# Rotary queries and keys of the second attention: halves rotated together, then moved by transfers

## The diff under test

- Query and key projections of a head no longer come out as one tile each. The weight columns are sorted when the chunks are split, so that one tile holds the first halves (rows 0 to 63 of the query on partitions 0 to 63, of the key on 64 to 127) and the other tile the second halves.
- VectorE rotates both together, with full 128-partition operations: four multiplications and two additions per head (before, in rounds with a scan: four operations on 64 partitions, two multiplications and two additions; in the last round the additions were GpSimd's).
- Four transfers of 64 x 512 float32 (128 KB each) per head, on SyncE's queue, bring the rotated halves into the query and key tiles; the scores wait for them.
- The chunk loads on the same queue are placed between these transfers, by the step of the last use of the slot.
- Sine rows get their sign, and the two biases their halves, when the weights are staged.

```diff
+def last_use(chunk):
+    kind, i, s = chunk
+    return {"v": G2 * i + G2 - 2, "qk": 2 * i, "wo": s + 2 if s < STEPS - 1 else s}.get(kind, STEPS)
...
+            def raw_part(m, i, n):
+                raw = raw_at(m)
+                if CHUNKS[mine[m]][0] != "qk":
+                    return raw[:, CH // n * i:CH // n * (i + 1)]
+                z, j = divmod(i, n // 2)
+                k = 2 * KC // (n // 2)
+                return raw.rearrange("p (h c z d) -> p z h c d", c=2, z=2, d=P // 2)[:, z, k * j:k * (j + 1)]
...                         (pair_part is the same for the bf16 side, with z ahead of c)
+                    def rope_move(h):
+                        for i in range(2):
+                            sp.wait_ge(s_["a_free"], a_pos["qk", h, i] + 1)
+                            if h >= 2 and i == 0:
+                                sp.wait_ge(s_["b_full"], 2 * (h - 1))
+                            for w in range(2):
+                                half = P // 2
+                                sp.dma_start(qr[half * i:half * (i + 1), h % 2, w],
+                                             rp[half * w:half * (w + 1), i]).then_inc(s_["rope_q"], 16)
...
-                        for n in range(PRE, CHUNK_AT["w1", 2]):
+                        for n in range(PRE, NRING):
                             load_chunk(n)
+                        for s in range(STEPS):
+                            if s < H2:
+                                rope_move(s)
+                            for n in range(NRING, CHUNK_AT["w1", 2]):
+                                if last_use(CHUNKS[n - NRING]) == s:
+                                    load_chunk(n)
...
                     def scores(h):
-                        if by_pool:
-                            pe.wait_ge(s_["rope_f"], len(by_pool) * (h + 1))
-                        for w in by_dve:
-                            pe.wait_ge(s_["a_free"], a_pos["qk", h, w] + 1)
+                        pe.wait_ge(s_["rope_q"], 64 * (h + 1))
...
-                                nc.tensor.matmul(split_bank(n), identf[:], raw_at(m)[:, c], start=True, stop=False)
-                                nc.tensor.matmul(split_bank(n), negb, pair[:, m % NPAIR, 0, c], start=False,
+                                nc.tensor.matmul(as_part(m, split_bank(n)), identf[:], raw_part(m, q, KC), start=True, stop=False)
+                                nc.tensor.matmul(as_part(m, split_bank(n)), negb, pair_part(m, 0, q, KC), start=False,
                                                  stop=True).then_inc(s_["pe_split"], 1)
...
-                        nc.scalar.activation(pair[:, m % NPAIR, 0], raw_at(m), ACT.Copy).then_inc(s_["ch_hi"], 1)
+                        if CHUNKS[mine[m]][0] == "qk":
+                            nc.scalar.activation(pair_part(m, 0, 0, 2), raw_part(m, 0, 2), ACT.Copy).then_inc(*own.one())
+                            nc.scalar.activation(pair_part(m, 0, 1, 2), raw_part(m, 1, 2), ACT.Copy).then_inc(s_["ch_hi"], 1)
+                        else:
+                            nc.scalar.activation(pair[:, m % NPAIR, 0], raw_at(m), ACT.Copy).then_inc(s_["ch_hi"], 1)
...
-                                nc.gpsimd.tensor_tensor(halves(qr[:, s % 2, w]), halves(rp[:, w]), rother[w],
-                                                        ALU.add).then_inc(s_["rope_f"], 1)
...
-                    def rope_in(s, w):      (see above)
+                    def rope(s):
+                        srcs = [PS[:, a_bank[Af.n + i]] for i in range(2)]
+                        bias = [bqk[:, i, s:s + 1] for i in range(2)]
+                        if s:
+                            dve.wait_ge(s_["a_free"], a_pos["qk", s - 1, 1] + 1)
+                        for i in range(2):
+                            dve.wait_ge(s_["a_full"], Af.n + i + 1)
+                            nc.vector.scalar_tensor_tensor(sines[1 - i], srcs[i], bias[i], ropet[:, 1], ALU.add,
                                                            ALU.mult).then_inc(*own.one())
+                        for i in range(2):
+                            nc.vector.scalar_tensor_tensor(srcs[i], srcs[i], bias[i], ropet[:, 0], ALU.add,
                                                            ALU.mult).then_inc(*own.one())
                             dve.wait_ge(*own.now())
+                            if s and i == 0:
+                                dve.wait_ge(s_["rope_q"], 64 * s)
+                            nc.vector.tensor_tensor(rp[:, i], srcs[i], sines[i],
+                                                    ALU.add if i else ALU.subtract).then_inc(*Af.one())
```

More of the change, by code:

```diff
@@ L187 @@
 NUNIT = NU * DS
-POOL_ROPE = ()
 SCAN_BESIDE = [[]] + [list(range(NU * _s, NU * (_s + 1))) for _s in range(DS)]
@@ L211 @@
 q_part q_rest q_parts m_parts ones pv1 on_hi on_lo z_silu gated cx_hi cx_lo pad_zero conv_done
-u_done sp_log delta_done du_done da_done bx_done prod_done y_acc rope_in rope_f rope_hi
+u_done sp_log delta_done du_done da_done bx_done prod_done y_acc rope_q rope_hi
 rope_lo nmax2 exp2 sum_inv p_norm o_hi o_lo router_in router_exp comb hm_hi hm_lo x_added dve_own
@@ L252, in build @@
         causb = sb("causb", [P, P], BF16)
+        bqk = sb("bqk", [P, 2, H2])
         par = sb("par", [P, NPAR])
@@ L372, in halves @@
             return a.rearrange("p (a n) -> p a n", a=2)
-        rother = (halves(rtmp), halves(turned_in))
+        sines = (rtmp, turned_in)
         pf_off = ((0, P, 3 * P, 6 * P), (more0 + 3 * P, 14 * P, more0, 10 * P))
@@ L444, in run, with pair_part, as_part @@
             dl_out, du_out = (mem_first.dl, mem_first.du) if alone else (mem_later.dl, mem_later.du)
+            def raw_part(m, i, n):
[5 more added lines that the diff above has]
+                return raw.rearrange("p (h c z d) -> p z h c d", c=2, z=2, d=P // 2)[:, z, k * j:k * (j + 1)]
+            def pair_part(m, half, i, n):
+                to = pair[:, m % NPAIR, half]
+                if CHUNKS[mine[m]][0] != "qk":
+                    return to[:, CH // n * i:CH // n * (i + 1)]
+                z, j = divmod(i, n // 2)
+                k = 2 * KC // (n // 2)
+                return to.rearrange("p (h z c d) -> p z h c d", c=2, z=2, d=P // 2)[:, z, k * j:k * (j + 1)]
+            def as_part(m, a):
+                return a if CHUNKS[mine[m]][0] != "qk" else a.rearrange("p (h c d) -> p h c d", c=2, d=P // 2)
             mine = list(range(NCH_ALONE)) if alone else list(range(NCH_ALONE, NCH)) if first else []
             fxt = ht if alone or first else htx
-            by_pool = POOL_ROPE if scan_beside else (0, 1)
-            by_dve = [w for w in range(2) if w not in by_pool]
             spa = spa_alone if alone else spa_later
@@ L979, in split @@
                             for q in range(KC):
-                                n, c = KC * m + q, slice(D * q, D * (q + 1))
+                                n = KC * m + q
                                 if n >= len(SPLIT_BANKS):
                                     pe.wait_ge(s_["pe_lo"], n + 1 - len(SPLIT_BANKS))
-                                nc.tensor.matmul(split_bank(n), identf[:], raw_at(m)[:, c], start=True, stop=False)
-                                nc.tensor.matmul(split_bank(n), negb, pair[:, m % NPAIR, 0, c], start=False,
+                                nc.tensor.matmul(as_part(m, split_bank(n)), identf[:], raw_part(m, q, KC), start=True, stop=False)
+                                nc.tensor.matmul(as_part(m, split_bank(n)), negb, pair_part(m, 0, q, KC), start=False,
                                                  stop=True).then_inc(s_["pe_split"], 1)
@@ L1231, in chunk_lo @@
                             act.wait_ge(s_["pe_split"], n + 1)
-                            nc.scalar.activation(pair[:, m % NPAIR, 1, D * q:D * (q + 1)], split_bank(n),
+                            nc.scalar.activation(pair_part(m, 1, q, KC), as_part(m, split_bank(n)),
                                                  ACT.Copy).then_inc(s_["pe_lo"], 1)
@@ L1358, in _ @@
                         nc.scalar.activation(causb[:], causf, ACT.Copy).then_inc(*own.one())
-                        nc.scalar.activation(ropet[:], ropet[:], ACT.Copy, scale=SCALE2 ** 0.5).then_inc(*own.one())
+                        nc.scalar.activation(ropet[:, 0], ropet[:, 0], ACT.Copy, scale=SCALE2 ** 0.5).then_inc(*own.one())
+                        half = P // 2
+                        for z, c in ((0, SCALE2 ** 0.5), (half, -SCALE2 ** 0.5)):
+                            sine = ropet[z:z + half, 1]
+                            nc.scalar.activation(sine, sine, ACT.Copy, scale=c).then_inc(*own.one())
+                        for i in range(2):
+                            for c, name in enumerate(("bq2", "bk2")):
+                                nc.scalar.activation(bqk[half * c:half * (c + 1), i],
+                                                     col(name, 0, H2)[half * i:half * (i + 1)],
```

(16 more changed lines are left out.)

## The program it belongs to

```python
def _rotate_half(x):
    x1, x2 = jnp.split(x, 2, axis=-1)
    return jnp.concatenate((-x2, x1), axis=-1)

q = (h @ wq + bq).reshape(b, s, H, HD).transpose(0, 2, 1, 3)   # H = 16, HD = 128
k = (h @ wk + bk).reshape(b, s, H, HD).transpose(0, 2, 1, 3)
q = q * cos + _rotate_half(q) * sin
k = k * cos + _rotate_half(k) * sin
scores = jnp.einsum('bhqd,bhkd->bhqk', q, k) / math.sqrt(HD)   # then causal mask, softmax, values
```

## Baseline

| What | Value |
|---|---|
| Time, median of 3 runs | 2682.27 us (2680.32 to 2683.39) |
| The profiled execution: its time / its span | 2678.82 us / 2676.9 us |
| Busy over the span: TensorE (PE) | 2225.4 us (83%) |
| VectorE (DVE) | 1842.8 us (69%) |
| ScalarE (ACT) | 1322.8 us (49%) |
| GpSimd (POOL) | 1056.9 us (39%) |
| Mean granted TensorE clock, share of 2.4 GHz | 0.905 |
| DMA, mean over the span | 89 GB/s |

### Profiler output for the unedited kernel

One profiled execution on the slowest core, in us unless ns is written; L12 is line 12 of the kernel. 1 busy time (PEld: TensorE's weight loads), 2 busy tenths in 40 slices (PEclk: granted clock), 3 DMA queues, 4 the chain that ended last, 5 costly groups with the idle time before them and its releaser, 6 DMA issues. The chain is left out here.

```text
span 2676.9 us, 28385 instructions
## 1 busy us (share of the span) xinstructions
PE 2225.4 (83%) x9976; PEld 999.0 (37%) x9976; DVE 1842.8 (69%) x2613; ACT 1322.8 (49%) x2269; POOL 1056.9 (39%) x500
## 2 busy tenths in 40 slices
PE   3467566799978888899987888899987888899989
PEld 1222112355543223445543223345543223455544
DVE  5678885899974654899974663899974663544431
ACT  6445554565552555565552455465552455243431
POOL 2677871476632011376633011376643011211121
PEclk7777768899998999899998999899998999899989
DMA  5585521422214102322215102222215002211111
GB/s 203 175 224 198 184 72 32 176 81 95 95 53 84 45 17 79 119 95 86 87 59 98 44 9 84 100 98 95 95 56 105 33 13 87 91 48 64 63 60 64
DMA packets 74366, 238.48 MB, mean 89 GB/s; under 512 B 10912, under 2 KB 27808, under 8 KB 55024
## 3 DMA queue, kind: packets, MB, share of 16 engines
q1 hardware_dynamic: 48880, 152.76, 19.0%
q10 hardware_dynamic: 25344, 83.90, 9.4%
HBM read 190.35 MB, written 41.68 MB: 87 GB/s over the span
## 5 line engine op out<-in xcount | busy, mean ns | idle before, releaser
L2142 DVE TENSOR_REDUCE nm<-PS 128x1 f32<-128x512 f32 x512 | 333.1, 681 | 201.7 <-PE PS L1024 200.4
L1622 POOL TENSOR_TENSOR ys<-ys,region 128x1024 f32<-128x1024 f32 x128 | 340.6, 2662 | 256.0 <-DVE region L1843 256.0
L1633 POOL TENSOR_TENSOR region<-region 128x1024 f32<-128x1024 f32 x128 | 375.5, 2935 | 70.9 <-DVE region L1825 33.2
L1516 ACT ACTIVATE region<-PS 128x1024 f32<-128x1024 f32 x256 | 257.9, 1022 | 234.8 <-PE PS L1035 230.7
L414 PE MATMUL PS<-ht,pair 128*128 128x512 bf16 x768 | 302.9, 394 | 76.5 <-PEq L431 25.5
L415 PE MATMUL PS<-ht,pair 128*128 128x512 bf16 x768 | 301.6, 393 | 0.0
L416 PE MATMUL PS<-ht,pair 128*128 128x512 bf16 x768 | 301.0, 392 | 0.0
L1024 PE MATMUL PS<-region 96*128 96x512 bf16 x512 | 215.2, 428 | 84.5 <-DVE nm L2142 82.3
L1839 DVE TENSOR_TENSOR_SCAN region<-region 128x1024 f32<-128x1024 f32 x96 | 273.7, 2851 | 0.7 <-POOL region L1633 0.7
L1035 PE MATMUL PS<-region 99*128 99x512 bf16 x512 | 204.9, 421 | 38.3 <-ACT region L1516 36.7
L1293 ACT ACTIVATE region<-PS 128x512 f32<-128x512 f32 (+1 forms) x192 | 100.8, 525 | 224.6 <-PE PS L783 219.1
(11 more groups left out here) (230 smaller groups left out, 4185.7 us busy)
## 6 DMA issues: line engine op xcount, KB each, us to landing
pair<-pair_d SPq DMA_DIRECT2D x96, 1024.0 KB, 4.9
region<-xd_d ACTq DMA_DIRECT2D x128, 256.0 KB, 3.4
pair<-chunks ACTq DMA_DIRECT2D x24, 1024.0 KB, 7.4
pair_d<-pair ACTq DMA_DIRECT2D x24, 1024.0 KB, 4.8
region<-stk_d SPq DMA_DIRECT2D x120, 128.0 KB, 5.5
stk_d<-region SPq DMA_DIRECT2D x20, 384.0 KB, 2.9
xt<-x SPq DMA_DIRECT2D x4, 1024.0 KB, 6.3
x_d<-xt SPq DMA_DIRECT2D x4, 1024.0 KB, 4.4
```

The costliest lines, as they stand in the source:

```text
L1516: nc.scalar.activation(pt1[:, n % 2, q - 1:q + 1], src, ACT.Exp, scale=SCALE1).then_inc(*Bf.one())
L1622: nc.gpsimd.tensor_tensor(y, y, mem.bx[:, i % 2], ALU.add).then_inc(s_["y_acc"], 1)
L1633: nc.gpsimd.tensor_tensor(mem.bx[:, i % 2], mem.du[:, NE * u:NE * (u + 1)], mem.bb[:, s % 2].unsqueeze(1).to_broadcast([P, NE, S]), ALU.mu ...
L2142: nc.vector.tensor_reduce(nm1[:, c % 2, i:i + 1], src, AX.X, ALU.max, negate=True).then_inc(*Af.one())
```

## On the chip

New time over old: 0.9882, so faster.

The changed kernel took 2653.15 us (median of 4 runs, 2650.44 to 2656.07) against 2681.3 us (2678.9 to 2683.39, four runs with the profiled one) for the kernel before on the same chip: ratio 0.9882, 95% interval 0.9867 to 0.9898. That is 28 us less, inside the range and clearly more than the 17 us that were forecast. The profiled execution is the slowest of the four, 2656.07 us with a span of 2654.2 us, while that of the kernel before was its fastest, so the two spans differ by only 22.7 us.

What follows compares the result with a forecast made beforehand. The prediction took VectorE to bound the early steps beside a scan and TensorE the late ones, with TensorE's idle time capping the gain. It summed 2682 - 18 + 1 = 2665 us, range 2650 to 2686.

Steps and rivals of the forecast that it cites:

- VectorE sets the pace in the early steps, TensorE in the late ones: Second attention, rounds with a scan: VectorE's gapless 15.13 us step limits early steps, TensorE those with the output projection.
- The change takes 1.54 us per head from VectorE: Rotation in rounds with a scan: VectorE's work per head falls from 5.96 to 4.42 us, 74 us over three rounds.
- TensorE can use only its idle time, 6 us per round: Attentions beside a scan: TensorE's idle time caps the gain at 6 us per round, 18 us for three.
- The last round gains nothing: Last round: VectorE is idle already and TensorE the limit, so moving two additions from GpSimd to VectorE costs nothing.
- The split costs 1 us: Splitting of the weights: the strided split was priced at about 1 us of added time.
- The transfers fit into the slack, landing in 3 to 5 us: Between rotation and scores: 512 KB in four pieces lands in 3 to 5 us, inside some 9 us of slack.
- The rival, transfers behind a chunk load and 2710 us: Transfers queue behind a 4.9 us chunk load, reach most heads' scores about 1 us late; about 2710 us; slower had 0.14.

## Afterwards

### Why the prediction was right in its direction and too small in its size

The forecast was 2665 us from 18 us of gain and 1 us of cost; the measured time is 2653 us against 2681 us before. The main cause of the gain: the rotation on VectorE became shorter, so that its scan gets ahead of a GpSimd operation with which it cannot run at the same time. In the early steps the two engines form a loop, and its length went from 15.13 us a step to 28.43 us for two steps. Round two's attention went from 299.2 to 286.9 us: 4.3 us in five early steps, 2.5 us in the step behind them (15.75 to 13.27 us), 3.2 us in the eight late steps and 2.2 us ahead of the first of them all. The other two attentions beside the scan went from 299 to 288 us each. With the two multiplications put back on VectorE the kernel took 2684 us, as before; with one small operation more in the changed kernel, which delayed the scan by 0.53 us per head, the early steps took 15.13 us again. That the time still fell inside the range (2650 to 2686 us) is owed to the width of the range, since the gain itself was 1.6 times the forecast.

- *VectorE sets the pace in the early steps, TensorE in the late ones.* This failed as a mechanism in the early steps. VectorE's 58.72 busy us of 60 included waiting: its scan takes 2.26 us alone and showed 2.68 us, and up to 4.27 us in the experiments. The pace of 15.13 us was that of a loop through GpSimd's four operations, the scan and the product. With VectorE's work cut by 1.5 us per head in the kernel before they still took 15.15 us, and with it cut by 1.4 us more in the changed kernel they stayed at 14.2 us. In the late steps TensorE was not the only limit: one step in four has no gap on VectorE and went from 16.7 to 14.76 us, while the others follow TensorE.
- *The change takes 1.54 us per head from VectorE.* About right: from the end of the product to the row maxima there were 1177.41 - 1171.36 = 6.05 us before, and 1167.37 - 1163.27 = 4.10 us after. That is 0.4 us more than counted. About half of it lies in the two sine multiplications: the second starts 0.66 us after the first, where it was 0.79 us before, although the program has no wait between the two in either kernel. Just this 0.4 us decided in the early steps: with two operations fewer but the old order, the kernel before reached only 2671 us, its scan 0.22 us behind the start of GpSimd's fourth operation, where the changed kernel's is 0.25 us ahead in every second step.
- *TensorE can use only its idle time, 6 us per round.* This is the step that failed, a term of the sum: the gain measured 10.5 to 12.3 us per round, 34 in three. TensorE's idle time had been read from one window of 60 us and a fully busy one at the end, with 2 us added for the first steps. In the trace before TensorE was idle 4.1 us from 1140 to 1180, 4.0 from 1180 to 1240 and 2.2 from 1240 to 1300 us, together 10.3 us, and 21.9 us in the whole attention. That 10.3 is near the gain is chance. What the change used is 8.9 us of the 21.9 (13.0 us are left), and not mainly in the early steps: 1.9 us there, 2.8 in the step behind them, 3.2 in the late ones, where none was expected. The other 3.4 us of the gain came from TensorE's busy time, 277.35 to 273.94 us for the same 1283 matmuls, so idle time was no bound. Of these, 2.4 us lie in the early steps, where the granted clock was 0.98 of 2.4 GHz before and 1.00 after.
- *The last round gains nothing.* Right: its steps take the same time to within 0.1 us, and the whole round took 2.4 us more in the profiled execution.
- *The split costs 1 us.* Too low. The preparation was 5.4 us longer in the profiled execution; 1.8 us of it repeat in every kernel with the new small operations on ScalarE, while the rest is no larger than what two kernels with the same old staging differ by (round one starts at 486.7 or 491.0 us).
- *The transfers fit into the slack, landing in 3 to 5 us.* Right: 2.8 us in the median, 5.0 at most, and without them the kernel took 2650.5 us (ratio to before 0.9875, interval 0.9853 to 0.9897, against 0.9882). The rival, transfers behind a chunk load and 2710 us, did not come.

What stays open: the 2.2 us ahead of the first step were not followed, nor was the reason why as many matmuls were busy for 3.4 us less; why the second of two sine multiplications starts sooner now was not tested; and the exact price of the strided split lies under the spread of the runs. A delay of the changed kernel by an operation that GpSimd cannot block was not run.

### What to carry to other kernels

- A busy engine is not always a working one. Compare an operation's duration with its shortest in the same trace; where the same scan takes 2.26 and 4.27 us, look at what the neighbour engine runs at that moment, and search for the loop whose length is the period to the hundredth.
- In such a loop time comes in jumps. Removing 1.5 us ahead of a blocked operation gave nothing in the early steps, another 0.4 us gave almost 1 us a step, and 1.4 us more gave nothing again. Changes that move the start of a blocked operation should be tried in pairs before they are judged.
- Sum the idle time of the next limit over all windows of the stage, not over one, and do not take the sum for the gain: here 21.9 us stood idle per round, 8.9 us were used, and 12.3 us were gained.

### What the runs showed of the hardware that was not expected

- VectorE's scan (128 x 1024, both inputs in SBUF) and GpSimd's two-input operations of that size exclude each other: 2.26 and 2.35 us alone; when they overlap, the later one ends 2.1 us (scan) after the earlier one's end, and shows up to 4.43 us (scan) or 4.35 us (GpSimd). A 64 x 256 operation with two SBUF inputs took 0.60 us, and 2.14 us where GpSimd was in its way. Operations with one input in PSUM (the product, 1.22 us; the rotation's multiplications, 0.75 us) kept their time beside GpSimd.
- A delay of 0.53 us per head on an engine that was 93% busy (53.26 of 57 us) cost 33 us in a kernel of 2653 us; an estimated 14 us of that are the added operation's own waits for GpSimd.
- VectorE multiplications (512 columns, one input in PSUM) with no wait between them started 0.66 us apart where all began at partition 0, also those on 64 partitions alone in the changed kernel with two operations more. Before, the two of a pair read and wrote opposite halves of the partitions and started 0.79 us apart, with no wait between them either. That the halves are the reason is not shown.
- TensorE's granted clock fell between the first and the last step only in the kernels with early steps of 15.13 us. In the kernel before it was 0.60 of 2.4 GHz from 1145 to 1149 us of the span, so mostly at 1.2 GHz, after TensorE had been busy 1.08 of the 4 us before. All four such kernels have one or two stretches like it in each of these attentions, and the four with 14.2 us have none. It cost no time here: the step with the stretch took 15.12 us, as those beside it.
